# A shorter prologue for an attention and FFN kernel: unit 0 first, its first quad straight from SBUF, all FFN work inside the loop

## The chip, the core and the metric

The kernel runs on one core of a Trainium2 chip. The metric is the device time of one execution in microseconds (us), lower is better. PE is TensorE's matmul queue and PEld its weight loads, DVE is VectorE, ACT is ScalarE, POOL is GpSimd, SP is SyncE, which here only starts DMAs; SPq and ACTq are rows for the DMAs that SP and ACT issue.

## The reference

```python
xn = layernorm(x)                                  # x: 4 x 1024 x 128, all float32
qkv = (xn @ Wqkv.T + bqkv).reshape(B, S, 3, 16, 8) # 16 heads of 8 columns
q, k = rms_norm(q, qn_w), rms_norm(k, kn_w)        # over the 8 columns of a head
s = softmax(q @ k.T / sqrt(8)) @ v                 # per batch and head, S = 1024
s = s.reshape(B, S, 128) @ Wproj.T + bproj
gate, up = xn @ (w_gate / 127).T, xn @ (w_up / 127).T    # 128 -> 384
g = silu((silu(gate) * up) @ (w_down / 127).T)           # 384 -> 128
out = x + s * g
```

## The kernel before

The 4096 rows are cut into 8 **units** of 512 rows, two to a batch. One **body** of the loop does the attention of one unit: its 512 queries against the 1024 keys of its batch, in 32 **steps**, that is 4 **quads** of 4 heads with 8 key tiles each. A step has two **groups**; one `exp` on ACT (`probs<-scores`, 128x1024, L783) turns a group of scores into probabilities. In step n PE first weighs v with the probabilities of step n-1 (`weigh_v`, L690, 8 instructions, `heads_o<-probs,v_ring`), then makes the scores of step n+1 (`score_step`, L677), and then does the **jobs** that a table lists for the step. There are three banks of scores for the groups, so `score_step(n+1)` needs the first `exp` of step n done, and `weigh_v(n)` its second.

All jobs share one PSUM bank, `misc`: PE fills it, DVE empties it, and only then comes the next job. A *gate* or *up* job is a third of an FFN product (128x512, L559), *qkv* is one of four tiles (128x384, L545), a *down* step is one of four tiles of the last product (L567), *proj* (L575) is the output product of the unit before. Body i of before (i = 0 to 5) prepares unit i+2: gates in steps 4 to 6, qkv in 7 to 10, ups in 12, 14 and 16, down in 20, 22, 24 and 26; bodies 6 and 7 have proj alone. ACT adds a tanh over the gates and one over the result y.

DVE works strictly in the order of its code. For unit i+2 it normalises x, transposes it in 16 blocks of 32x32 columns, takes sums and the reciprocal roots (nine 128x128 instructions for three Newton steps), transposes k and q, weights them, and splits each float32 into a high and a low part. SP stores the parts to DRAM (`k_rows`, `q_rows`), each row twice, and loads them from there into `k_ring` and `q_ring`, a quad at a time. SP is strictly in order too: the loads of body i+1 stand behind the stores of unit i+2. DVE also takes the heads out of PSUM after each quad (`take_heads`), and PE can start the next quad's `weigh_v` only then (`o_free`); three sets of row statistics (`x_sums`, `x_rsqrt`) cover all later units and run in body 0.

Ahead of the loop a prologue computes q, k and v of units 0 and 1 and the whole FFN of both. It ends with `score_step(0, 0)`. `keep_warm` is a run of matmuls whose result nobody reads. A general path for large norm weights stands at the end and isn't taken with these inputs.

## Time and profile before

| | us |
|---|---|
| median of 3 runs | 591.44 |
| lowest and highest | 591.0 and 592.75 |
| the profiled execution | 592.06 |
| its span, first to last instruction | 590.3 |

The rows below are from this one execution, in us from the start of its span. The span divides into the prologue (to 56.18, the first `exp`), six bodies with preparation (about 67 each), two without, and a tail of some 12 us behind the last `exp`.

### The profile page before, as it was taken

The page shows a single profiled execution, that of the slowest core. Times are in us where ns is not written, and L with a number is a line of the kernel's source. Part 1 is how long each engine was busy: PE and PEld are TensorE (multiplying, and loading weights), DVE is VectorE, ACT ScalarE, POOL GpSimd, SP SyncE. Part 2 cuts the span into 40 slices and gives each one's busy share as a digit, 9 for nine tenths or more (in the row PEclk, how much of TensorE's full clock was granted, in tenths as well). Part 3 has the DMA queues.
Part 4 walks back from the last instruction along what each step waited for, and adds up shares of the span by engine and source line. Part 5 has one row for each costly group of instructions (what it writes and reads, how often), then busy time and mean ns, then how long its engine had stood idle before and what let it go on. Part 6 is the DMA issues. An engine that isn't in the chain of part 4 may idle for free.

```text
span 590.3 us, 9738 instructions
## 1 busy us (share of the span) xinstructions
PE 506.0 (86%) x3532; PEld 156.6 (27%) x3532; DVE 312.0 (53%) x840; ACT 497.0 (84%) x531; POOL 64.2 (11%) x161
## 2 busy tenths in 40 slices
PE   0969899989998899989998899989999888888883
PEld 0436222322222222322222222322232211121111
DVE  5886548785682738735593738736594200020002
ACT  0203799998999899998899899998999999999992
POOL 3540011000220011000130011000130000000000
PEclk9998999999999999999999999999999999999997
DMA  7038100420016200320016200230015300010000
GB/s 216 3 137 302 62 1 1 144 72 18 2 72 231 72 2 1 133 83 18 2 70 213 85 9 2 96 118 19 1 58 201 118 19 19 18 37 2 1 0 21
DMA packets 25698, 39.53 MB, mean 67 GB/s; under 512 B 2224, under 2 KB 11312, under 8 KB 25648
## 3 DMA queue, kind: packets, MB, share of 16 engines
q1 hardware_dynamic: 24064, 37.75, 18.8%
q10 hardware_dynamic: 1584, 1.12, 0.6%
q8 instruction: 29, 0.48, 0.3%
q14 instruction: 21, 0.17, 0.1%
HBM read 20.00 MB, written 18.87 MB: 66 GB/s over the span
## 4 chain that ended last, share of the span: by engine, by line
PE 45%; ACT 27%; DVE 13%; issue 12%; DVEq 1%; DMA 1%; ACTq 0%; POOL 0%
ACT probs L783 26%; PE heads_o L690 17%; PE scores L677 11%; PE misc L559 7%; PE misc L567 5%; DVE a_xT L859 4%; PE misc L545 4%; DVE a_xn L831 1%; DVE heads_t L958 1%; DVE post_room L954 1%; PE misc L575 1%; DVE post_room L973 1%; DMA norm_rows<-in_kn_w 1%; DVEq L864 0%; DVE rs_t L838 0%
## 5 line engine op out<-in xcount | busy, mean ns | idle before, releaser
L783 ACT ACTIVATE probs<-scores 128x1024 f32<-128x1024 f32 x512 | 480.0, 1054 | 37.5 <-PE scores L677 36.7
L690 PE MATMUL heads_o<-probs,v_ring 128*32 128x512 f32 x2048 | 272.8, 604 | 37.5 <-ACT probs L783 31.7
L677 PE MATMUL scores<-q_ring,k_ring 32*128 32x512 f32 x1024 | 129.5, 495 | 11.0 <-ACT probs L783 3.7
L677 PEld LDWEIGHTS scores<-q_ring,k_ring 32*128 32x128 f32 x1024 | 49.1, 181 | 229.2 <-ACT probs L783 201.4
L958 DVE STREAM_TRANSPOSE heads_t<-heads_o 128x512 f32<-128x512 f32 x32 | 22.9, 716 | 121.4 <-PE heads_o L690 121.4
L690 PEld LDWEIGHTS heads_o<-probs,v_ring 128*32 128x32 f32 x2048 | 40.7, 107 | 129.9 <-ACT probs L783 87.1
L859 DVE STREAM_TRANSPOSE a_full<-a_sq 32x128 f32<-32x128 f32 x192 | 58.0, 302 | 3.0
L559 PE MATMUL misc<-a_xT,w_ffn 128*128 128x512 f32 x72 | 40.5, 644 | 7.3 <-DVE post_room L973 5.3
L464 POOL TENSOR_TENSOR a_sq<-a_qk 128x1024 f32<-128x1024 f32 x6 | 11.4, 1895 | 248.5 <-DVE v_all L903 248.5
L567 PE MATMUL misc<-w_ffn,gate 128*128 128x128 f32 x192 | 31.4, 308 | 3.8 <-DVE gate L934 3.8
L489 POOL COPY v_ring<-v_all 128x32 f32<-128x32 f32 x128 | 22.5, 227 | 83.6 <-PE heads_o L690 77.6
L859 DVE STREAM_TRANSPOSE a_xT<-a_xn 32x128 f32<-32x128 f32 x96 | 29.0, 302 | 2.1 <-issue 0.5
L567 PEld LDWEIGHTS misc<-w_ffn,gate 128*128 128x128 f32 x192 | 26.0, 208 | 11.1 <-issue 6.4
L902 DVE TENSOR_TENSOR a_qk<-misc,bqkv_b 128x256 f32<-128x256 f32 x28 | 11.9, 425 | 29.1 <-PE misc L545 28.6
L545 PE MATMUL misc<-wqkv,a_xT 128*128 128x384 f32 x56 | 26.3, 552 | 0.5 <-DVE v_all L903 0.4
L911 DVE COPY gate<-misc 128x512 f32<-128x512 f32 x18 | 12.4, 690 | 21.6 <-PE misc L559 21.6
L472 POOL TENSOR_TENSOR a_sq<-a_qk,rs_y 128x512 f32<-128x512 f32 x14 | 18.1, 1312 | 45.4 <-DVEq L853 42.4
L942 DVE SCALAR_TENSOR_TENSOR g_all<-tanh_y,y 128x512 f32<-128x512 f32 x8 | 5.5, 692 | 25.5 <-ACT tanh_y L763 25.4
L755 ACT ACTIVATE tanh_gate<-scores 128x1536 f32<-128x1536 f32 x2 | 2.9, 1452 | 16.7 <-DVE gate L934 16.2
L838 DVE TENSOR_REDUCE rs_t<-a_sq 128x128 f32<-128x1024 f32 x7 | 8.5, 1220 | 12.5 <-POOL a_sq L464 12.1
L559 PEld LDWEIGHTS misc<-a_xT,w_ffn 128*128 128x128 f32 x72 | 10.7, 188 | 16.5 <-issue 8.1
L915 DVE SCALAR_TENSOR_TENSOR tanh_gate<-tanh_gate,gate 128x512 f32<-128x512 f32 x18 | 12.5, 693 | 2.8 <-issue 1.0
(87 smaller groups left out, 254.6 us busy)
## 6 DMA issues: line engine op xcount, KB each, us to landing
q_ring<-q_rows SPq DMA_DIRECT2D x32, 256.0 KB, 4.7
k_ring<-k_rows SPq DMA_DIRECT2D x16, 512.0 KB, 5.5
q_rows<-a_parts SPq DMA_DIRECT2D x14, 512.0 KB, 3.8
k_rows<-a_parts SPq DMA_DIRECT2D x14, 512.0 KB, 3.7
x_all<-in_x SPq DMA_DIRECT2D x8, 256.0 KB, 7.5
out<-joined_x SPq DMA_DIRECT2D x8, 256.0 KB, 2.3
k_rows<-post_room SPq DMA_DIRECT2D x2, 512.0 KB, 3.9
...
```

The costliest lines, as they stand in the source:

```text
L472: nc.gpsimd.tensor_tensor(ws.qkn[:, :, some].rearrange("p t (h d) -> p t h d", d=HD), heads, r.unsqueeze(3).broadcast_to(heads.shape), ALU ...
L489: move = nc.gpsimd.tensor_copy(v_ring[:, q, t, :, 0:HD], src.rearrange("p (h d) -> p h d", d=HD))
L545: last = nc.tensor.matmul(ws.bank[:, 0:3 * D], ws.xT[:, arg * P:(arg + 1) * P], wqkv[:], start=True, stop=True)
L559: nc.tensor.matmul(misc_ap, w, first_ws.xT, start=True, stop=True).then_inc(main.filled, 1)
L567: last = nc.tensor.matmul(misc[:, t * D:(t + 1) * D], gate[:, c, t * P:(t + 1) * P], w_ffn[:, 2, c * D:(c + 1) * D], start=c == 0, stop=c ...
L677: last = nc.tensor.matmul(scores[:, (g + j // 2) % SRING, j % 2, :], k_ring[rows, q, t * P:(t + 1) * P].bitcast(F32R), q_ring[rows, q, :]. ...
L690: last = nc.tensor.matmul(heads_o[j * VW:(j + 1) * VW, :], v_ring[:, q, t, j, :], probs[:, (2 * n + j // 2) % PRING, j % 2, :], start=t == ...
L783: nc.scalar.activation(probs[:, g % PRING, :, :], scores[:, (i * GROUPS + g) % SRING, :, :], ACT.Exp, scale=SCORE_SCALE).then_inc(probs_re ...
L859: nc.vector.transpose(out.rearrange("p (t s) -> p t s", t=T)[b:b + VW, :, a:a + VW], tiles[a:a + VW, :, b:b + VW])
L911: nc.vector.tensor_copy(gate[:, arg, :], misc_ap).then_inc(main.free, 1)
L915: nc.vector.scalar_tensor_tensor(tanh_gate[:, arg, :], tanh_gate[:, arg, :], 1.0, gate[:, arg, :], ALU.add, ALU.mult)
L958: return nc.vector.transpose(heads_t[:].rearrange("p b m -> p (b m)"), heads_o[:])
```

## The change

- **Prologue.** Units 0 and 1 are normalised one after the other on DVE and transposed by PE; ACT copies xT out of PSUM. Unit 0's four qkv tiles go to banks of their own, DVE takes them, ACT squares them. Unit 1's tiles get their bias from an added matmul with a row of ones, and ACT takes them. DVE does both units' norm products, one unit at a time. The FFN of both units is gone from the prologue, and so are q and k of unit 1 from there on.
- **First quad.** After the split of unit 0, SP (k) and ACT (q) copy 32 rows of the parts straight into every fourth row of the rings, eight DMAs of 64 KB. `score_step(0, 0)` waits for these. Unit 1's k of the first quad follows in four more; `score_step(4, 0)` waits for them. The other quads go through DRAM as before.
- **Loop.** Body i now does the FFN of unit i, in all eight bodies, and qkv of unit i+2 in bodies 0 to 5. Body 0 also turns k and q of unit 1 (steps 2 and 4). Jobs stand mostly in every second step. DVE's transposes are cut into four pieces of four blocks, one a step.
- **Buffers.** Two workspaces by the parity of the unit, xT in a ring of three; the normalised x of a unit lies in `g2_all` until g2 is written there.

```diff
-PREP_JOBS = [(7, "qkv", 0), (8, "qkv", 1), (9, "qkv", 2), (10, "qkv", 3)]
-FFN_JOBS = [(4, "gate", 0), (5, "gate", 1), (6, "gate", 2), (12, "up", 0), (14, "up", 1), (16, "up", 2),
-            (26, "down", 0)]
-DOWN_STEPS = {20: 0, 22: 1, 24: 2, 26: 3}
...
-X_STATS_STEPS = (26, 28, 29)
...
+class Plan:
+
+    def __init__(self, jobs, down_steps, gate_tanh, y_tanh, rms_steps=(), k_t=0, q_t=0, x_t=0):
...
+        self.k_split, self.q_split = k_t + 4, q_t + 4
...
+FIRST_PLAN = Plan([(2, "kT", 1), (4, "qT", 0)] + at_steps((6, 8, 10), GATES) + at_steps((12, 14, 16, 18), QKVS)
+                  + at_steps((20, 22, 24), UPS), (26, 28, 29, 30), 24, 63, (19, 20, 21), k_t=22, q_t=27, x_t=7)
+PREP_PLAN = Plan([(2, "proj", 0)] + at_steps((3, 13, 15), GATES) + at_steps((5, 7, 9, 11), QKVS)
+                 + at_steps((17, 19, 21), UPS), (23, 25, 27, 29), 33, 62, (12, 13, 14), k_t=16, q_t=21, x_t=1)
+LAST_PLAN = Plan([(2, "proj", 0)] + at_steps((4, 6, 8), GATES) + at_steps((11, 13, 15), UPS),
+                 (17, 19, 21, 23), 20, 50)
+FIRST_STATS_STEP = 5
+X_STATS_STEPS = (29, 30, 31)
...
+            def first_k(u, c):
+
+                for r in range(PARTS):
+                    sp.dma_start(k_ring[PARTS * c + r::PARTS * PARTS, 0, u * UNIT:(u + 1) * UNIT],
+                                 workspaces[u].parts[0:QUAD * HD, 1, c, :]).then_inc(kq_loaded[0], 16)
...
+                if i < UNITS - 2:
+                    store_k(i + 2)
+                    sp.wait_ge(q_stored, (i + 2) * Q_STORED)
+                    store_q(i + 2)
...
+            for t in range(T):
+                qkv(0, t, first_qkv[t]).then_inc(qkv0_filled, 1)
+            pe.wait_ge(xT_copied, 2)
+            pe.wait_ge(row_set, 1)
+            for t in range(T):
+                nc.tensor.matmul(second_qkv[t][:, 0:3 * D], ones_row[:], bqkv_b[0:1, :], start=True, stop=False)
+                qkv(1, t, second_qkv[t], start=False).then_inc(qkv1_filled, 1)
+            pe.wait_ge(qkv0_taken, T)
+            keep_warm(2, first_qkv[3])
+            pe.wait_ge(kn_ready, 1)
+            turn(0, 1, first_qkv[0]).then_inc(turned, 1)
+            pe.wait_ge(qn_ready, 1)
+            turn(0, 0, first_qkv[1]).then_inc(turned, 1)
+            keep_warm(6, first_qkv[3])
...
                 if n == 0 and i == 0:
-                    pe.wait_ge(second.free, N_SECOND)
-                if t == 0:
-                    pe.wait_ge(kq_loaded[q], kq_landed(i))
+                    pe.wait_ge(weighted0, 2)
+                    pe.wait_ge(qkv1_taken, T)
+                    pe.wait_ge(kq_loaded[0], (FIRST_DMAS - PARTS * PARTS) * 16)
+                elif t == 0 or n == T and i == 0:
+                    pe.wait_ge(kq_loaded[q], kq_landed(q, i))
...
+            norm(1, first_ws).then_inc(kn_ready, 1)
+            norm(0, first_ws).then_inc(qn_ready, 1)
+            bound_weights()
+            dve.wait_ge(weighted0, 1)
+            split(1, first_ws, k_high, k_split)
+            dve.wait_ge(weighted0, 2)
+            split(0, first_ws, q_high, q_split)
+            dve.wait_ge(qkv1_taken, T)
+            sum_squares(second_ws)
+            for piece in (1, 2, 3, 4):
+                rms(piece, second_ws)
+            norm(1, second_ws).then_inc(kn_ready, 1)
+            norm(0, second_ws).then_inc(qn_ready, 1)
...
+                    if i > 0 and n == 1:
+                        gate_of_y(i - 1)
...
+                    if prep and plan.x_t <= n < plan.x_t + 4:
+                        transposed_x(i + 2, n - plan.x_t)
...
+                    if prep and plan.q_t <= n < plan.q_t + 4:
+                        transposed_qk(0, i + 2, n - plan.q_t)
+                    elif prep and n == plan.q_split:
+                        split_transposed(0, i + 2, q_stored, (i + 1) * Q_STORED, q_split)
+                    if i == 0 and n in X_STATS_STEPS:
```

How this moves instructions shows at three places. The first is DVE at the end of body 0, steps 24 to 31 before (q transposed, heads of quad 2, split of q of unit 2, y of unit 2, statistics):

```order
L859 STREAM_TRANSPOSE a_full<-a_sq 32x4x32 x15
L958 STREAM_TRANSPOSE heads_t<-heads_o 128x512 [waits probs_used]
L963 RECIPROCAL denom_r<-heads_t 128x16
L965 TENSOR_TENSOR post_room<-heads_t,denom_r 128x16x8
L875 TENSOR_SCALAR a_full<-a_full,norm_w 128x512
L889 TENSOR_SCALAR a_parts<-a_full 128x512 [waits q_stored]
L894 TENSOR_TENSOR a_parts<-a_full,a_parts 128x512
L921 COPY y<-misc 128x512 [waits filled]
L813 BN_STATS stats<-x_all 128x6 x10
L816 BN_AGGR mv<-stats 128x2 x10
```

and the same engine now, steps 27 to 31:

```order
L888 STREAM_TRANSPOSE a_full<-a_sq 32x4x32 x11
L823 BN_STATS stats<-x_all 128x6 x10
L826 BN_AGGR mv<-stats 128x2 x10
L969 COPY y<-misc 128x512 [waits filled]
L888 STREAM_TRANSPOSE a_full<-a_sq 32x4x32 x4
L823 BN_STATS stats<-x_all 128x6 x10
L826 BN_AGGR mv<-stats 128x2 x10
L908 TENSOR_SCALAR a_full<-a_full,norm_w 128x512
L920 TENSOR_SCALAR a_parts<-a_full 128x512 [waits kq_loaded0,q_stored]
L925 TENSOR_TENSOR a_parts<-a_full,a_parts 128x512
L833 TENSOR_SCALAR rs_x<-mv 128x20
```

Both long statistics and y's copy now stand ahead of the split of q of unit 2; before, they stood behind it. The second place is SP at the passage from body 0 to body 1, before:

```order
L345 DMA q_rows<-a_parts 256x1x512 [waits q_split]
L345 DMA q_rows<-a_parts 256x1x512
L356 DMA q_ring<-q_rows 128x512 [waits q_stored,probs_used,k_stored,b_q_stored]
L356 DMA q_ring<-q_rows 128x512 [waits probs_used] x3
L374 DMA out<-joined_x 128x4x128 [waits out_ready]
```

and now:

```order
L340 DMA q_rows<-a_parts 256x1x512 [waits q_split,q_stored]
L340 DMA q_rows<-a_parts 256x1x512
L351 DMA q_ring<-q_rows 128x512 [waits probs_used,q_stored,k_stored]
L351 DMA q_ring<-q_rows 128x512 [waits probs_used] x3
L368 DMA out<-joined_x 128x4x128 [waits out_ready]
```

This order is kept: the loads of q for body 1 stand behind the stores of unit 2's q. The third is DVE at the start of body 1, before (heads of the last quad, then x of unit 3, then the output of unit 0):

```order
L954 STREAM_TRANSPOSE post_room<-post_room 128x512
L831 TENSOR_SCALAR a_xn<-x_all,mv,ln_r 128x128 x4
L859 STREAM_TRANSPOSE a_xT<-a_xn 32x4x32 x16
L973 TENSOR_TENSOR post_room<-misc,bproj_b 128x512 [waits filled]
L979 SCALAR_TENSOR_TENSOR post_room<-post_room,g_all 128x512
L984 TENSOR_TENSOR joined_x<-post_room,x_all 128x512 [waits out_stored]
L911 COPY gate<-misc 128x512 [waits filled] x3
```

and now:

```order
L987 STREAM_TRANSPOSE post_room<-post_room 128x512
L841 TENSOR_SCALAR g_all<-x_all,mv,ln_r 128x128 x4
L975 SCALAR_TENSOR_TENSOR g_all<-tanh_y,y 128x512 [waits y_tanh_done]
L888 STREAM_TRANSPOSE xT_ring<-g_all 32x4x32 x4
L1006 TENSOR_TENSOR post_room<-misc,bproj_b 128x512 [waits filled]
L1012 SCALAR_TENSOR_TENSOR post_room<-post_room,g_all 128x512
L1017 TENSOR_TENSOR joined_x<-post_room,x_all 128x512 [waits out_stored]
L888 STREAM_TRANSPOSE xT_ring<-g_all 32x4x32 x4
L959 COPY gate<-misc 128x512 [waits filled]
L888 STREAM_TRANSPOSE xT_ring<-g_all 32x4x32 x8
L931 TENSOR_TENSOR b_qk<-misc,bqkv_b 128x256 [waits filled]
```

The same work stands there, with the join pulled ahead of three quarters of the transposes, and y's last product (L975) moved in from the end of the body before. The qkv jobs of PE wait for the last of the 16 blocks.

## Rows read from the trace of the kernel before

**Rows 1.** The page's busy times: us, share of the span, instructions.

```profile
PE 506.0 (86%) x3532; PEld 156.6 (27%) x3532; DVE 312.0 (53%) x840; ACT 497.0 (84%) x531; POOL 64.2 (11%) x161
```

**Rows 2.** Timeline of ACT, body 1, prologue's end: start, us, engine, line, idle before.

```profile
56.18 3.78 ACT L783 ACTIVATE probs<-scores 128x1024 f32<-128x1024 f32 x4 [5.46 <-PE scores L677]
...
152.04 3.78 ACT L783 ACTIVATE probs<-scores 128x1024 f32<-128x1024 f32 x4 [0.34 <-PE scores L677]
156.17 3.78 ACT L783 ACTIVATE probs<-scores 128x1024 f32<-128x1024 f32 x4 [0.34 <-PE scores L677]
...
172.09 3.78 ACT L783 ACTIVATE probs<-scores 128x1024 f32<-128x1024 f32 x4 [0.24 <-PE scores L677]
176.02 3.78 ACT L783 ACTIVATE probs<-scores 128x1024 f32<-128x1024 f32 x4 [0.16 <-PE scores L677]
...
467.72 12.95 ACT L783 ACTIVATE probs<-scores 128x1024 f32<-128x1024 f32 x14 [0.46 <-PE scores L677]
```

**Rows 3.** Timeline of ACT, the tanh of y near the end of bodies 0 and 1.

```profile
120.56 0.65 ACT L763 ACTIVATE tanh_y<-y 128x512 f32<-128x512 f32 x1
...
187.53 0.65 ACT L763 ACTIVATE tanh_y<-y 128x512 f32<-128x512 f32 x1
```

**Rows 4.** Timeline of PE, body 1: a job, and the weighing in two steps.

```profile
153.55 1.13 PE L559 MATMUL misc<-a_xT,w_ffn 128*128 128x512 f32 x2
154.61 1.06 PE L690 MATMUL heads_o<-probs,v_ring 128*32 128x512 f32 x8
...
156.04 1.06 PE L690 MATMUL heads_o<-probs,v_ring 128*32 128x512 f32 x8
```

**Rows 5.** Timeline of the prologue, all engines.

```profile
6.99 1.64 DVE L813 BATCH_NORM_STATS2 stats<-x_all 128x6 f32<-128x128 f32 x8
...
12.35 1.11 DVE L831 TENSOR_SCALAR a_xn<-x_all,mv,ln_r 128x128 f32<-128x128 f32 x4
...
15.36 3.13 POOL L460 TENSOR_SCALAR w_ffn<-probs 128x1152 f32<-128x1152 int32 x1 [9.95 <-DMA bproj_b<-in_bproj]
...
15.55 1.65 PE L545 MATMUL misc<-wqkv,a_xT 128*128 128x384 f32 x2
...
16.31 1.95 DVE L1075 TENSOR_TENSOR norm_w<-norm_w,shrink 128x1 f32<-128x1 f32 x1
...
20.47 0.91 PE L545 MATMUL misc<-wqkv,a_xT 128*128 128x384 f32 x2
...
24.80 1.22 DVE L838 TENSOR_REDUCE rs_t<-a_sq 128x128 f32<-128x1024 f32 x1 [0.48 <-ACT a_sq L749]
...
41.12 0.69 DVE L894 TENSOR_TENSOR a_parts<-a_full,a_parts 128x512 f32<-128x512 f32 x1
...
43.84 5.49 PE L567 MATMUL misc<-w_ffn,gate 128*128 128x128 f32 x24 [3.78 <-DVE gate L934]
```

**Rows 6.** Windows with the granted clock (third figure from the right).

```profile
42.00:44.00 2.00, 0.16 (x1) 0.16 (x1) 1.79 (x3) 0.11 (x1) 0.00 (x0) 0.67 1.01 372
44.00:46.00 2.00, 2.00 (x10) 2.00 (x11) 0.63 (x1) 1.34 (x1) 0.00 (x0) 0.50 1.04 382
```

**Rows 7.** Timeline of DVE, body 1: transposing x, and one Newton instruction.

```profile
129.38 5.04 DVE L859 STREAM_TRANSPOSE a_xT<-a_xn 32x128 f32<-32x128 f32 x16
...
157.23 0.29 DVE L804 TENSOR_TENSOR rs_t<-rs_t,rs_x 128x128 f32<-128x128 f32 x1
```

**Rows 8.** Timeline of DVE, end of body 0: a set of statistics.

```profile
116.09 2.02 DVE L813 BATCH_NORM_STATS2 stats<-x_all 128x6 f32<-128x128 f32 x10
118.18 0.77 DVE L816 BATCH_NORM_AGGREGATE mv<-stats 128x2 f32<-128x6 f32 x10
```

**Rows 9.** Timeline of SP's queue, end of body 0.

```profile
113.74 1.22 SPq L345 DMA_DIRECT2D q_rows<-a_parts  x2
```

**Rows 10.** The tile q_ring from 100 to 135: its four loads.

```profile
DMA to landing us min/median/max: 2.8/4.2/4.8
```

**Rows 11.** The page's DMA issues: count, KB, median us to landing.

```profile
out<-joined_x SPq DMA_DIRECT2D x8, 256.0 KB, 2.3
```

More of the change, by code:

```diff
@@ L553, in ffn_job, with turn, qkv @@
-            def ffn_job(name, arg, i, jobs):
-                need(pe, main.free, jobs.free(name, arg))
-                if (name, arg) == ("gate", 0):
-                    pe.wait_ge(xT_ready, i + 1)
+            def turn(u, m, bank):
+                return transposed(bank, [workspaces[u].qkn[:, t, m * D:(m + 1) * D] for t in range(T)])
+            def qkv(u, t, bank, start=True):
+                return nc.tensor.matmul(bank[:, 0:3 * D], xT_ring[:, u % 3, t * P:(t + 1) * P], wqkv[:],
+                                        start=start, stop=True)
@@ new lines, in turn_job, with qkv_job, ffn_job @@
+            def turn_job(name, m, jobs):
+                need(pe, free, jobs.free(name, m))
+                pe.wait_ge(kn_ready if m else qn_ready, 2)
+                turn(1, m, misc_ap).then_inc(filled, 1)
+            def qkv_job(t, u, jobs):
+                need(pe, free, jobs.free("qkv", t))
+                if t == 0:
+                    pe.wait_ge(xT_ready, u - 1)
+                qkv(u, t, misc_ap).then_inc(filled, 1)
+            def ffn_job(name, arg, u, jobs):
+                need(pe, free, jobs.free(name, arg))
+                if (name, arg) == ("gate", 0) and u == 0:
+                    pe.wait_ge(w_ready, 1)
@@ new lines, in split, with turn_job @@
+            def split(m, ws, high, done):
+                dve.drain()
+                high_part(m, ws).then_inc(high, 1)
+                dve.drain()
+                low_part(m, ws).then_inc(done, 1)
+            def turn_job(name, m, jobs):
+                ws = workspaces[1]
+                dve.wait_ge(filled, jobs.filled(name, m))
+                nc.vector.tensor_scalar(ws.full[:, m, :], misc_ap, norm_w[:, m:m + 1], None, ALU.mult
+                                        ).then_inc(free, 1)
+                split(m, ws, (q_high, k_high)[m], (q_split, k_split)[m])
```

715 lines of the change are left out of this document (326 added, 389 removed).

## The prediction

> **What bounds the kernel now.** The busy times come first [rows 1]: PE 86% and ACT 84%, too close to name one, so the loop has to be read by steps. In a stretch without jobs ACT sets the pace: 14 `exp` back to back take 12.95 us with the last one's 1.03, so 0.917 each and 3.67 for two steps [rows 2]. PE needs 1.43 a step from one weighing to the next when nothing holds it, and an FFN job adds 1.06 [rows 4]. Two steps with one FFN job take 4.13 on ACT's rows (152.04 to 156.17), two with a down 3.93 (172.09 to 176.02) [rows 2]: the job makes the next scores late, and nothing buffers more than a step. So an isolated FFN job costs 0.45 and an isolated down or qkv 0.26 (a qkv pair of instructions is 0.91, a little under the FFN pair). Where jobs stand in consecutive steps PE is the bound and each costs its whole overhang: 1.43 + 1.06 - 1.84 = 0.65, or 0.43 for qkv. A body with preparation lasts 187.53 - 120.56 = 66.97 [rows 3]; one without is 64 x 0.917 = 58.7 plus 0.57 for the late scores behind proj (the 0.46 before 467.72 and the last `exp`'s overlap of 0.11), 59.3. The first `exp` starts at 56.18 [rows 2]. With body 0 at 68.6 (to 124.8, from the tanh at 120.56 and four more `exp`; PE waits there once for x), five bodies at 66.97, two at 59.4 and a tail of 11.8 the sum is 56.2 + 68.6 + 334.9 + 118.8 + 11.8 = 590.3, the span.
>
> **Prologue, what is gained.** I follow the chain for unit 0. DVE can start its statistics by 6.99 or up to 1.6 earlier, since the norm bound's small instructions ahead of them have moved: first normalised tile at 11.2 instead of 12.35 [rows 5]. Four PE transposes and ACT's copy of 512 columns (0.65, as the tanh in rows 3) bring qkv to 13.7. The first pair of matmuls took 1.65 and a later one 0.91 [rows 5], so the four tiles take about 4.5: 18.2. DVE takes the last in two instructions of 256 and 128 columns (0.75, an estimate from 0.69 for 512 [rows 5] and 0.29 for 128 [rows 7]), ACT squares it (0.45, from 0.65 for 512 [rows 3]), the last quarter of the sum is 0.4 (1.22 for all [rows 5]): 19.9. Three small instructions (0.92) and nine Newton ones of 0.29, 0.366 apart [rows 7], give 24.2; two products of 0.69 + 0.08 [rows 5] 25.7. The norm bound follows on DVE (1.9): 27.7. PE has meanwhile eight matmul pairs for unit 1 and two of `keep_warm`, so it turns k at 26.8 and q at 27.4; ACT weights q at 27.8 to 28.4. DVE's two splits, four instructions of 0.43 to 0.69 with waits, end at 30.5. ACT issues four DMAs, the last at 31.1. Their landing is in no row of this size between these places: from below the 2.3 of a store of 256 KB [rows 11], from above the 4.8 of a load that runs behind two stores [rows 10], because SP issues four stores of 512 KB at that moment. I take 3.3, near the lower, as only 64 KB are moved. Scores at 34.4, first `exp` at **35.0** against 56.18: **-21.2** (33.5 to 38.5 with the bounds, and the DVE takes delayed or not).
>
> On that last point the row is the 1-column product at 16.31, which took 1.95 while POOL's scaling of the weights ran from 15.36 for 3.13 [rows 5]. The Trainium skill (SBUF — State Buffer, "Who interferes with whom") says that a DVE instruction with two SBUF inputs waits for a GpSimd one that reads SBUF, and one with a single SBUF input doesn't; the row agrees with the first half. By it the takes, with one input in PSUM, are free, and without it they would come up to 2 us later.
>
> **Body 0, what is given back: +20.2.** (a) *Unit 1's k.* After 30.5 DVE does unit 1's sums, roots and products: 1.3 + 0.9 + 3.3 + 0.8 = 6.3, k ready at 36.8. PE turns it in step 2, behind the scores of step 3, from 40.25 (35.0 and two steps and more) to 40.9; weighting, high and low part take 2.1 (to 43.0), the DMA issues end at 43.9 and land by 45.9. `score_step(4)` could have gone at 41.9. ACT idles **4.1**. (b) *The clock.* Before, PE had no matmul for 3.78 us ahead of 43.84 [rows 5], and the granted clock was 0.67 of full speed in 42 to 44 and 0.50, the 1.2 GHz level, in 44 to 46 [rows 6]. A wait of 4.0 in (a) is of that size; at half speed the next two steps take 2 x 2.86 and a turn of 1.26: **+2.5** (0 or 2.5). (c) *DVE's queue.* Behind the split of q of unit 1 (53.4) stand the statistics of unit 2 (1.45 + 12 x 0.24) and its normalisation (1.15); the gate copy of step 6 is at 59.6 instead of 56, and the first heads are out at 61.7 instead of 59. ACT's groups 12 to 27 take 18.75 us instead of 14.7, tanh included: **+4.1**. (d) From group 28 (72.1) to 63: 36 x 0.917 = 33.0, three qkv 0.8, three ups 1.35, one down 0.3, three in a row 1.2, tanh of y 0.5, and two waits for DVE: the heads of quad 2, which stand behind up 1, the k pieces and the roots, cost some 1.6, and y's copy behind ten statistics (2.02 + 0.77 [rows 8]) 1.3. That ends at 112.3. (e) *The passage to body 1.* SP loads q for body 1 only behind the stores of unit 2's q, and these wait for its split in step 31. On DVE there stand in one unbroken row from the roots at 91.9: up 1, half the k pieces, heads, up 2, two k pieces, split of k, three q pieces, statistics, y, a q piece, statistics, split of q. That is 1.45 + 2.5 + 1.5 + 1.45 + 2.5 + 1.8 + 3.8 + 2.9 + 0.7 + 1.3 + 2.9 + 1.8 = 24.6 (16 blocks are 5.04 [rows 7]), so the split ends at 116.6. SP's two issues take 1.22 [rows 9] and the load behind them 4.8 [rows 10]: 122.7. PE would have wanted these scores at 110. ACT idles **11.5**; first `exp` of body 1 at 123.8. Body 0 lasts 88.8 against 68.6. Even with no backlog on DVE this can't vanish: y's copy needs the down of step 30, and behind it come 0.7 + 1.3 + 2.9 + 1.8, then 1.2 + 4.8, so 12 us where one step of 1.8 is spare. These 12 us without a matmul also drop the clock: **+2.1** in body 1 (0 to 2.5).
>
> **Bodies 1 to 5: +1.7 each, +8.5.** By the prices above, after: proj 0.57, gate 0 right behind it 0.63, 0.8 for the last three qkv, two gates 0.9, three ups 1.35, four downs 1.04, tanh 1.37 and 0.52 = 7.2 (from start to next start a gate tanh takes 1.37, since its end overlaps the next `exp`, and one of y 0.52). Before, with gates and qkv in a row but gate tanh covered by them, the same count gives 8.1. But DVE is in the way. From the heads (1.1 behind the last weighing) it has 2.1 of heads, 1.2 of normalising, 0.8 of y (new here), 5.04 of pieces, 2.2 of join and 0.7 of gate copy ahead of the last block: done at 13.1 from the body's start, while PE asks for qkv 0 at 11.6: some 2.0 on ACT. The gate tanh now waits for a copy that stands behind the roots (0.5), and the heads of quad 2 come 0.9 late behind q pieces. 7.2 + 2.0 + 0.5 + 0.7 = 10.4 against 8.1: +2.3, and with none of DVE's waits -0.9. I take 1.7, nearer the upper, since two of the three waits are under 1 us and within what I can misplace.
>
> **Bodies 6 and 7: +5.6 each, +11.2.** They get the FFN that the prologue loses: six FFN jobs 2.7, four downs 1.04, the two tanh 1.37 + 0.52. All prices are rows of body 1, and ACT, the bound there, has no idle time to give.
>
> **Sum.** -21.2 + 20.2 + 2.1 + 8.5 + 11.2 = +20.8. The profiled execution (592.06, span 590.3) would be 612.9; it is 0.6 above the median of 591.44, so the median becomes **612.2**.
>
> **Rivals.**
> *Lighter, 603, 25%.* The clock stays up in (a) (-2.5), and half of DVE's waits in bodies 1 to 5 are hidden (-1.3 x 5): -9. For it: those waits are differences of long sums. Against: three independent queues would all have to be shorter.
> *Heavier, 618, 16%.* The 64 KB copies take as long as loads behind stores do, and the four stores of 512 KB are in their way: start at 38.5 and unit 1's k later by 2. For it: landings spread from 2.8 to 4.8 in four loads [rows 10]. The Trainium skill (DMA: Bandwidth & Descriptors, "Anatomy of one DMA") gives about 2.0 us fixed plus the bytes at 436 GB/s for another way of issuing, an estimate of 2.2 for 64 KB; by it the start would be at 33.9 and the sum about 611, and no row of before has such a copy.
> *DVE keeps pace, 586, faster than before, 9%.* One mechanism: DVE's instructions overlap more than single rows show, so that it is never the late one. Then the passage costs nothing (-11.5 - 2.1) and bodies 1 to 5 get shorter by 0.9 each instead of longer by 1.7 (-13): 612.2 - 26.6 = 586. It decides where the split of q of unit 2 ends 12 us sooner than I have it, at 104.6. Against it is the order alone: y's copy in step 30 stands ahead of that split.
> *It doesn't start earlier, 623, 3%.* Some chain I don't see (POOL's copies of v, the takes of unit 1 by ACT) holds the first scores to 45.
> The forecast itself, 608 to 616, has 45%; 2% is left for about no change.
>
> **The numbers.** The likeliest case gives 612.2. A range from 600 to 620 takes in forecast, lighter case and most of the heavier one. Faster by over 0.3%, which is about what a measurement of this kernel can tell from no change: 0.09; within it 0.02; slower 0.89.
>
> **What would show it.** First `exp` at 33.5 to 38.5. A gap of about 4 on ACT behind the eighth `exp`, with k_ring's load as its releaser, and a clock of 0.5 behind it. A gap of 11 to 12 before body 1's first `exp`, with SP's stores of q ahead of the load. In bodies 1 to 5 a wait of PE's qkv (L535) for the last block of transposes, period 68 to 69.5. Bodies 6 and 7 at 64.9 each. If the gap before body 1 is under 4, my reading of DVE's order is wrong; if the last two bodies are under 62, the price of a job is.

## The result, and the profile after

The kernel after takes **628.65 us** (median of 4 runs, 626.44 to 634.07) against 592.02 before (591.0 to 592.75, 4 runs): a ratio of 1.064, 95% interval 1.058 to 1.070. It is slower, as forecast, but by 37 us where 21 were forecast, and the range ended at 620. The profiled execution was the longest of its kernel: 634.07, span 632.3.

The page of the kernel after: busy times (us, share of the span, instructions), then DVE's busy tenths and the granted clock in 40 slices.

```profile
span 632.3 us, 9813 instructions
...
PE 527.2 (83%) x3536; PEld 158.9 (25%) x3536; DVE 316.5 (50%) x859; ACT 506.7 (80%) x549; POOL 53.8 (9%) x156
...
DVE  4835448744582746744573736745573321132212
...
PEclk9968797869999998999999998999989999999997
```

ACT's busy time has grown by 9.7 [rows 1], with 18 instructions more; PE's has grown by 21.2, though it has only four more to do: the same instructions run for part of the time at 1.2 GHz. ACT's timeline, with start, duration, and the idle time before it with its releaser, gives the terms one by one:

```profile
35.95 3.87 ACT L793 ACTIVATE probs<-scores 128x1024 f32<-128x1024 f32 x4 [8.78 <-PE scores L661]
...
49.97 1.94 ACT L793 ACTIVATE probs<-scores 128x1024 f32<-128x1024 f32 x2 [4.89 <-PE scores L661]
...
66.35 1.94 ACT L793 ACTIVATE probs<-scores 128x1024 f32<-128x1024 f32 x2 [3.64 <-PE scores L661]
...
104.23 1.94 ACT L793 ACTIVATE probs<-scores 128x1024 f32<-128x1024 f32 x2 [3.92 <-PE scores L661]
...
117.32 0.63 ACT L740 ACTIVATE tanh_y<-y 128x512 f32<-128x512 f32 x1 [0.56 <-DVE y L969]
117.85 1.01 ACT L793 ACTIVATE probs<-scores 128x1024 f32<-128x1024 f32 x1
129.73 1.94 ACT L793 ACTIVATE probs<-scores 128x1024 f32<-128x1024 f32 x2 [10.87 <-PE scores L661]
...
273.13 0.65 ACT L740 ACTIVATE tanh_y<-y 128x512 f32<-128x512 f32 x1
...
291.79 3.77 ACT L793 ACTIVATE probs<-scores 128x1024 f32<-128x1024 f32 x4 [2.13 <-PE scores L661]
...
311.97 1.48 ACT L736 ACTIVATE tanh_gate<-gate 128x1536 f32<-128x1536 f32 x1 [1.06 <-DVE gate L959]
...
320.14 3.77 ACT L793 ACTIVATE probs<-scores 128x1024 f32<-128x1024 f32 x4 [2.04 <-PE scores L661]
...
344.93 0.65 ACT L740 ACTIVATE tanh_y<-y 128x512 f32<-128x512 f32 x1
...
498.22 3.77 ACT L793 ACTIVATE probs<-scores 128x1024 f32<-128x1024 f32 x4 [0.46 <-PE scores L661]
...
563.23 3.77 ACT L793 ACTIVATE probs<-scores 128x1024 f32<-128x1024 f32 x4 [0.46 <-PE scores L661]
```

In units of the span, before in brackets: the first `exp` is at 35.95 (56.18 [rows 2]), -20.2. Body 0 lasts 93.8 (68.6), +25.2. The five bodies with a full preparation together lose 25.7: the period is 71.5 to 71.8 from one tanh of y to the next (66.97 [rows 3]), and body 1 has 2.8 more. Bodies 6 and 7, now 65.01 each by the last two rows, give +11.4. The sum is 42.1, beside 42.0 between the spans (632.3 - 590.3).

The passage to body 1, on PE, DVE and SP's queue:

```profile
116.59 0.69 DVE L969 COPY y<-misc 128x512 f32<-128x512 f32 x1 [1.65 <-PE misc L565]
...
118.65 2.03 DVE L823 BATCH_NORM_STATS2 stats<-x_all 128x6 f32<-128x128 f32 x10
...
122.74 0.69 DVE L925 TENSOR_TENSOR a_parts<-a_full,a_parts 128x512 f32<-128x512 f32 x1
...
123.50 1.20 SPq L340 DMA_DIRECT2D q_rows<-a_parts  x2
124.82 2.36 SPq L351 DMA_DIRECT2D q_ring<-q_rows  x3
...
128.88 0.80 PE L661 MATMUL scores<-q_ring,k_ring 32*128 32x512 f32 x4 [11.33 <-DMA q_ring<-q_rows]
```

That is the row which the prediction described: PE waits 11.33, and ACT is idle for 10.87 where 11.5 were forecast. What it did not describe is behind the gate tanh of bodies 1 to 5. First PE there in body 2, then windows with the granted clock (third figure from the right; 1.00 is 2.4 GHz, 0.50 is 1.2):

```profile
239.89 0.51 PE L661 MATMUL scores<-q_ring,k_ring 32*128 32x512 f32 x4
242.69 1.06 PE L677 MATMUL heads_o<-probs,v_ring 128*32 128x512 f32 x8 [2.29 <-ACT probs L793]
243.68 0.50 PE L661 MATMUL scores<-q_ring,k_ring 32*128 32x512 f32 x4
244.12 2.07 PE L557 MATMUL misc<-xT_ring,w_ffn 128*128 128x512 f32 x2
246.12 1.73 PE L677 MATMUL heads_o<-probs,v_ring 128*32 128x512 f32 x8
```
```profile
242.00:244.00 2.00, 1.31 (x12) 0.38 (x12) 1.03 (x4) 2.00 (x3) 0.00 (x0) 1.00 0.00 0
244.00:246.00 2.00, 2.00 (x6) 0.50 (x2) 0.00 (x0) 2.00 (x3) 0.00 (x0) 0.52 0.00 0
246.00:248.00 2.00, 2.00 (x13) 0.39 (x12) 1.67 (x3) 0.20 (x1) 0.00 (x0) 0.62 0.00 0
```

PE pauses 2.29 us, resumes at full speed, and a microsecond later its clock is at half: the up job takes 2.07 instead of 1.12, a weighing up to 1.73 instead of 1.06, and ACT then misses 2.14 (at 248.34). It is so once in each of the five bodies, 2.04 to 2.16 on ACT.

### The profile page after: what moved, and what is told of

It reads as the page before. It is cut to its first block, busy times and chain, and to the rows that moved or that the text cites. A ratio compares the mean times of both kernels' runs of the same rounds, so it can differ in the third digit from the quotient of the medians.

```text
span 632.3 us, 9813 instructions
## 1 busy us (share of the span) xinstructions
PE 527.2 (83%) x3536; PEld 158.9 (25%) x3536; DVE 316.5 (50%) x859; ACT 506.7 (80%) x549; POOL 53.8 (9%) x156
## 4 chain that ended last, share of the span: by engine, by line
PE 45%; DVE 19%; ACT 18%; issue 9%; DVEq 3%; DMA 2%; POOL 2%; ACTq 1%; SPq 1%
PE heads_o L677 19%; ACT probs L793 18%; PE scores L661 11%; PE misc L557 6%; PE misc L565 4%; PE misc L535 3%; DVE xT_ring L888 3%; DVE gate L959 2%; DVE heads_t L991 1%; DVEq L894 1%; DVE rs_t L814 1%; DVE rs_t L848 1%; POOL b_sq L456 1%; PE misc L573 1%; DVE rs_y L816 1%
## 5 line engine op out<-in xcount | busy, mean ns | idle before, releaser
L677 PE MATMUL heads_o<-probs,v_ring 128*32 128x512 f32 x2048 | 284.8, 629 | 36.9 <-ACT probs L793 24.9
L661 PE MATMUL scores<-q_ring,k_ring 32*128 32x512 f32 x1024 | 133.4, 510 | 38.8 <-DMA q_ring<-q_rows 11.3
L557 PE MATMUL misc<-xT_ring,w_ffn 128*128 128x512 f32 x96 | 59.1, 700 | 1.2 <-DVE gate L959 1.2
L991 DVE STREAM_TRANSPOSE heads_t<-heads_o 128x512 f32<-128x512 f32 x32 | 22.9, 716 | 59.7 <-PE heads_o L677 59.6
L888 DVE STREAM_TRANSPOSE a_full<-a_sq 32x128 f32<-32x128 f32 x96 | 29.0, 302 | 1.9 <-POOL a_sq L465 0.2
L888 DVE STREAM_TRANSPOSE xT_ring<-g_all 32x128 f32<-32x128 f32 x96 | 29.0, 303 | 1.8
L888 DVE STREAM_TRANSPOSE b_full<-b_sq 32x128 f32<-32x128 f32 x96 | 29.0, 302 | 1.7
L535 PE MATMUL misc<-wqkv,xT_ring 128*128 128x384 f32 x50 | 22.7, 535 | 8.2 <-DVEq L894 8.2
L456 POOL TENSOR_TENSOR b_sq<-b_qk 128x1024 f32<-128x1024 f32 x3 | 5.7, 1893 | 183.5 <-DVE v_all L932 183.5
L931 DVE TENSOR_TENSOR a_qk<-misc,bqkv_b 128x256 f32<-128x256 f32 x12 | 5.1, 425 | 28.2 <-PE misc L535 28.1
L557 PEld LDWEIGHTS misc<-xT_ring,w_ffn 128*128 128x128 f32 x96 | 15.3, 200 | 13.4 <-issue 11.4
L966 DVE SCALAR_TENSOR_TENSOR gate<-tanh_gate,misc 128x512 f32<-128x512 f32 x24 | 16.5, 688 | 1.8
```

The costliest lines, as they stand in the source:

```text
L535: return nc.tensor.matmul(bank[:, 0:3 * D], xT_ring[:, u % 3, t * P:(t + 1) * P], wqkv[:], start=start, stop=True)
L557: nc.tensor.matmul(misc_ap, w, xT_ring[:, u % 3, :], start=True, stop=True).then_inc(filled, 1)
L661: last = nc.tensor.matmul(scores[:, (g + j // 2) % SRING, j % 2, :], k_ring[rows, q, t * P:(t + 1) * P].bitcast(F32R), q_ring[rows, q, :]. ...
L677: last = nc.tensor.matmul(heads_o[j * VW:(j + 1) * VW, :], v_ring[:, q, t, j, :], probs[:, (2 * n + j // 2) % PRING, j % 2, :], start=t == ...
L888: nc.vector.transpose(out.rearrange("p (t s) -> p t s", t=T)[b:b + VW, :, a:a + VW], tiles[a:a + VW, :, b:b + VW])
L966: nc.vector.scalar_tensor_tensor(gate[:, arg, :], tanh_gate[:, arg, :], 0.5, misc_ap, ALU.mult, ALU.mult).then_inc(free, 1)
```

## The experiments

Each is an edit of the kernel after, with the rest unchanged, unless it says otherwise. Ratios are to runs of the kernel before on the same chip; its medians were 591.4 to 592.0, so gains in microseconds against the kernel after hold to about half a microsecond on that account.

**The passage and DVE's row, three runs.** `q_load_ahead`, on SP:

```
     if i > 0:
-        load_quads(i, range(QUADS))
+        load_quads(i, range(3 if i == 1 else 0, QUADS))
...
         sp.wait_ge(q_stored, (i + 2) * Q_STORED)
+        if i == 0:
+            load_quads(1, range(3))
         store_q(i + 2)
```

> SP alone is changed: the first three quads' loads of q for body 1, whose rows (unit 1's q) have been in DRAM since early in body 0, go ahead of the store of unit 2's q instead of behind it. No DVE, PE or ACT instruction moves. Theory 'queue order': the wait of 11.33 us before body 1's first scores goes, because it was only SP's order that tied the load to a split at 123.4. What is late next is on DVE: the heads of quad 3 stand behind that split and behind the twelve small instructions of x's statistics (to 126.5), so PE's first weighing of body 1 starts at about 127.3 and its third scores at 128.4; ACT has then done four exp of body 1 (3.7 us). The gap shrinks from 10.9 to about 6.5: 4 to 5 us faster, and 1 to 3 more if the clock falls less: 621 to 625 against 628.7. Rival 'DVE backlog': the gap is DVE's lateness in full, and wherever the load stands PE waits as long: within 1.5 us of 628.7, with the same 11 us idle on PE, now released by DVE.

Measured: 625.01 (623.84 to 628.03), ratio 1.059 [1.055, 1.062]. At the slow end of what was expected, and with the wait that was named as the next one:

```profile
116.68 1.07 PE L679 MATMUL heads_o<-probs,v_ring 128*32 128x512 f32 x8 [0.92 <-ACT probs L795]
117.67 0.50 PE L663 MATMUL scores<-q_ring,k_ring 32*128 32x512 f32 x4
125.14 1.94 PE L679 MATMUL heads_o<-probs,v_ring 128*32 128x512 f32 x8 [6.97 <-DVE heads_t L993]
```

The scores of body 1 no longer wait for q. PE gets one step further and waits 6.97 us for the heads of quad 3, behind the same split. `stats_early`, on DVE: `x_sums`, `x_rsqrt` and `norm_x` of unit 2 go ahead of `run_bodies`, the sums and roots of units 3 to 7 into step 2 of body 0.

> DVE alone is changed, in body 0: the statistics and the normalisation of unit 2 go ahead of the loop, where DVE was idle for 7.9 us (35.8 to 43.7), and those of units 3 to 7 into step 2, where it was idle for 7.6 us (45.8 to 53.4); nothing of them is left in steps 5 and 29 to 31. Theory 'queue order': the first gate copy comes 5 us sooner (60.95 to about 56) and the heads of quad 0 are no longer late, so ACT's gap of 3.6 at 66.35 goes and with it a fall of the clock, -4 to -6; in the passage only what stands behind y's copy counts, one statistics block of 2.9, so the wait before body 1 shrinks from 11.3 to 8.4 and no further, -3. Together 7 to 9 us faster: 620 to 622. Rival 'DVE backlog': the whole 8.6 us of statistics leave the row ahead of the split, so the passage alone gives back 5.8 or more, and the whole 10 to 12: 617 to 619.

Measured: 623.29 (622.34 to 629.39), ratio 1.057 [1.052, 1.063], 5.4 faster in the medians where 7 to 9 were expected. By the rows it is 9.2 (the tanh of y of body 1 at 192.41 instead of 201.65; the profiled run of the kernel after was its longest). The gap of 3.64 at 66.35 is gone, and PE's wait before body 1 is 8.6 instead of 11.3, as 'queue order' had it: the rival's 5.8 there are excluded.

> Both changes: the load of q ahead of the store on SP and the statistics early on DVE. Theory 'queue order': the passage is then free: the heads of quad 3 are out at about 120.5 against 117.5 wanted, which two steps of probabilities in hand nearly hide; the gap before or just behind body 1's start is 0 to 2 us, and the clock doesn't fall to half there. Against the kernel after: -4 to -6 for steps 6 to 9, -10 for the passage, -2.5 for the clock in body 1: 610 to 613. Rival 'DVE backlog': the two changes attack the same wait, and together give no more than the early statistics alone.

Measured: 614.82 (613.75 to 616.29), ratio 1.040 [1.038, 1.043], slower than the 610 to 613 expected. Together they gain 13.8, apart 3.6 and 5.4: each alone leaves the other's wait. ACT around the start of body 1 (113.4) now:

```profile
112.48 4.66 ACT L795 ACTIVATE probs<-scores 128x1024 f32<-128x1024 f32 x5
117.58 3.77 ACT L795 ACTIVATE probs<-scores 128x1024 f32<-128x1024 f32 x4 [0.43 <-PE scores L663]
```

The 11 us are gone there, so both halves of the reading hold: the load was tied to the split by SP's order alone, and DVE's row was what made that late. Inside body 1 ACT then waits 3.00 at 130.99, behind PE's wait of 1.68 for its first qkv and a fall of the clock (0.59 in 128 to 130); in the kernel after it waits 1.61 there.

**The clock, four runs.** `warm_tanh` and `warm_pauses` add matmuls without use on PE behind the scores, which wait only for the gate copy, so that they start no sooner than DVE has read the bank (`warm_tanh` has them in step 16 alone):

```
+    if plan is PREP_PLAN and n in (4, 16):
+        pe.wait_ge(free, jobs.filled("gate", 0 if n == 4 else HC - 1))
+        keep_warm(2, misc_ap)
```

> PE alone is changed: in bodies 1 to 5, step 16, behind the scores, two matmul calls without use (identity by wqkv into the misc bank, 0.91 us each, waiting for the copy of gate 2) run while ACT does the gate tanh; PE was idle for 2.29 us there. Nothing waits for them and the real instructions keep their order. Theory 'clock': the pause of 2.3 us is what lets the granted clock fall to 0.76 to 0.81 behind it (the up job took 2.07 instead of 1.12), so without a pause the up job is back at 1.1, ACT's gap of 2.1 at 248.3 goes, and each of five bodies gets 2 us shorter: 10 us faster, 618 to 619, period 69.4 instead of 71.5. Rival 'DVE and jobs': the extra 4.6 us of the period are waits for DVE and the prices of isolated jobs, the lower clock is only a sign of them: no change or, as the extra matmuls must be done too, 0 to 3 us slower.

Measured: 628.13 (626.64 to 628.4), ratio 1.062 [1.059, 1.064]: half a microsecond instead of ten. By the total the theory had fallen. The rows say otherwise. In body 2, of period 69.87, the clock is full throughout. In bodies 3 to 5 the fall has moved to the other pause, ahead of the first qkv:

```profile
283.55 1.62 PE L535 MATMUL misc<-wqkv,xT_ring 128*128 128x384 f32 x2 [1.94 <-DVEq L897]
```
```profile
238.00:240.00 2.00, 1.57 (x13) 0.52 (x14) 0.79 (x3) 2.00 (x4) 0.00 (x0) 1.00 0.00 0
...
282.00:284.00 2.00, 0.45 (x1) 0.48 (x2) 1.32 (x5) 1.79 (x2) 0.00 (x0) 0.80 0.00 0
284.00:286.00 2.00, 2.00 (x10) 0.22 (x9) 0.62 (x2) 0.00 (x0) 0.00 (x0) 0.50 0.00 0
```

In the kernel after, the same qkv (289.43) ran at full speed behind 1.95 us of waiting, and the clock fell 26 us later. So the total hid a fall that had gone and another that had come. That the dummies moved it isn't shown: in `stores_later` below, which has none, the fall of body 3 stands at this qkv too (282 to 288).

> The run warm_tanh removed the fall of the clock behind the gate tanh, and bodies 1 and 2 became shorter; but in bodies 3 to 5 the clock fell at another pause of PE, the 1.6 to 1.9 us before the first qkv, and the period stayed 71.5. So here both pauses get the matmuls without use: two calls in step 4, behind the scores, and two in step 16. Theory 'clock at any pause': no fall is left in bodies 1 to 5, every period is 69.4 to 69.9 (71.5 less 2.0, plus up to 0.2 for the dummies that overhang); five bodies give 8 to 10 us: 619 to 621 against 628.7. Rival 'a fall comes anyway': the clock falls once a body wherever PE is stretched a little, and filling two pauses moves it to a third one: periods of 71.5 again, 626 to 629.

Measured: 625.15 (621.5 to 625.54), ratio 1.055 [1.052, 1.059]. No window of bodies 1 to 5 is below full clock behind the passage, and the periods are 70.1 to 70.5. That is 1.3 to 1.4 a body instead of the 2 expected. Five of these make 6.7, of which the medians show 3.5, and 8 to 10 were expected; the difference isn't explained by the rows.

What a body lasts with neither a fall nor a dummy stands in body 5 of `stats_early`, where no window between 382 and 614 is below full clock. ACT, then PE:

```profile
407.20 0.65 ACT L740 ACTIVATE tanh_y<-y 128x512 f32<-128x512 f32 x1
...
477.04 0.65 ACT L740 ACTIVATE tanh_y<-y 128x512 f32<-128x512 f32 x1
```
```profile
423.13 0.88 PE L535 MATMUL misc<-wqkv,xT_ring 128*128 128x384 f32 x2 [1.58 <-DVEq L894]
...
448.21 1.06 PE L677 MATMUL heads_o<-probs,v_ring 128*32 128x512 f32 x8 [2.30 <-ACT probs L793]
```

Both pauses are there, and the period is 69.84. So a fall costs a body 1.6, the dummies of `warm_pauses` took back 0.3 of it, and such a pause can be followed by a fall but need not be.

`warm_start` has six more calls before the first scores and five before those of step 4.

> Matmuls without use in PE's two long waits at the start: six more calls (0.78 us each) before the first scores, where PE waited 5.2 us for q, and five before the scores of step 4, where it waited 4.6 for unit 1's k. No other instruction moves. Theory 'clock': the loop starts at full speed; steps 0 to 3 are shorter, k of unit 1 is turned 1 to 1.5 us sooner, and the scores of steps 4 and 5 don't run at 1.2 GHz: 2 to 4 us faster, 625 to 627. Rival: these steps wait for k's way through DVE and the DMA whatever PE's speed, and the clock costs nothing there: within 1 of 628.7.

Measured: 626.91 (625.97 to 631.66), ratio 1.062 [1.058, 1.067]: 1.7 faster, between the two. The wait for k stays 4.57 (4.89): the clock's low stretch there lay mostly under it.

`warm_all` fills all of these, the wait for the heads of quad 2, and the passage (14 calls).

> How much of the miss is the clock, in one run: the kernel after with matmuls without use in PE's pauses, at the start (six calls before the first scores, five before the scores of step 4), in body 0's step 24 (three, ahead of up 2, where PE waits for the heads of quad 2), in the passage to body 1 (14 calls, 0.78 each, for a wait of 11.3), and in steps 4 and 16 of bodies 1 to 5. All real instructions keep their order and what they wait for. Theory 'the clock is the missed term': no fall from the start to the end of body 5 except at the heads of quad 0; 1.4 a body in bodies 1 to 5 (as in warm_pauses), 2.5 in body 1 behind the passage, 2 behind the heads of quad 2, 2 at the start: 12 to 15 us faster, 614 to 617, which is what the prediction's sum gave plus the 0.7 a body of DVE's waits at their upper bound. Rival 'the waits are': filling the pauses lets the waits stand, and the total moves by the 3.5 of warm_pauses and little more: 622 to 625.

Measured: 619.65 (616.65 to 622.64), ratio 1.047 [1.043, 1.051], mean granted clock 0.987 against 0.944: 9.0 faster, between the theories, whose gap it splits. The clock costs the kernel after 9 us where its pauses could be filled. What is left in its profile, ahead of the last microseconds, is a fall at the heads of quad 0 (58 to 64), which has no dummies, and two short ones (124, 564). The passage still shows 10.93 of idle ACT: a dummy keeps the clock, not the data.

**Steps and prices, two runs.** `prep_as_before` changes the table for bodies 1 to 5 alone:

```
-PREP_PLAN = Plan([(2, "proj", 0)] + at_steps((3, 13, 15), GATES) + at_steps((5, 7, 9, 11), QKVS)
-                 + at_steps((17, 19, 21), UPS), (23, 25, 27, 29), 33, 62, (12, 13, 14), k_t=16, q_t=21, x_t=1)
+PREP_PLAN = Plan([(2, "proj", 0)] + at_steps((4, 5, 6), GATES) + at_steps((7, 8, 9, 10), QKVS)
+                 + at_steps((12, 14, 16), UPS), (20, 22, 24, 26), 16, 60, (11, 12, 13), k_t=15, q_t=21, x_t=1)
```

> Only the table of steps for bodies 1 to 5 is changed, to the steps of the kernel before: gates in steps 4 to 6, qkv in 7 to 10, the gate tanh at group 16, ups at 12, 14 and 16, downs at 20 to 26, y's tanh at group 60. The work is the same. The first qkv comes two steps later than DVE's last block of transposes, and the gate tanh falls where PE is behind ACT, so both pauses should go with real work in them. Theory 'clock at any pause': period 67.0 to 68.0 in all five bodies (66.97 before, and 0.8 of DVE's y product is new), 18 to 21 us faster: 608 to 611. Rival 'the FFN beside its own unit is dearer': the extra 4.6 a body come with the new work in a body, not with where it stands, and the period stays above 70: 621 or more.

Measured: 609.58 (608.99 to 611.42), ratio 1.032 [1.030, 1.034], 19.1 faster, periods 67.2 to 67.9. ACT in body 2:

```profile
211.90 1.49 ACT L736 ACTIVATE tanh_gate<-gate 128x1536 f32<-128x1536 f32 x1
213.27 5.86 ACT L793 ACTIVATE probs<-scores 128x1024 f32<-128x1024 f32 x6
...
235.24 7.44 ACT L793 ACTIVATE probs<-scores 128x1024 f32<-128x1024 f32 x8 [1.50 <-PE scores L661]
```

The tanh waits for nothing, since ACT reaches it while PE is behind with jobs in consecutive steps. The prediction had priced jobs in a row as the dearer layout; they are also the one that leaves PE no pause. No window from 132 to 598 is below full clock. So neither the FFN beside its own unit nor y's product of 0.8 on DVE costs a body much.

> The FFN of units 6 and 7 is left out (their gate and up and down jobs, both tanh and the product of y), so those rows of the output are not the reference's. By the prices of the prediction an FFN costs 5.6 in a body without preparation: 11.2 for both, 617.4 against 628.7, and the two bodies last 59.3 each. Rival: ACT alone bounds these bodies and hides part of the jobs, or the clock falls more often with less work on PE: less than 8 us faster.

Measured: 620.47 (615.25 to 622.11), ratio 1.046 [1.041, 1.051], 8.2 by the medians, of which each kernel's runs spread over 7. The rows are sharper: one body without FFN lasts 59.2 (498.18 to 557.41 on ACT) against 65.01, so 5.8 each, beside the 5.6 of the prediction.

**The stores beside the small copies.** `stores_later` issues `store_k(0)` and `store_q(0)` behind `first_k(1, 1)`.

> SP alone: the four stores of unit 0's k and q (512 KB each) are issued behind unit 1's direct copies to k_ring instead of ahead of the wait for them, so no store of SP is under way while ACT's and SP's direct copies of unit 0 land. Theory 'the small copies are slow by themselves': the last q copy is issued at about 31 and the first scores come at 34.9 to 35.2 as in the kernel after (35.10): within 1.5 of 628.7. Rival 'the stores are in their way' (the prediction's heavier case): the first scores come 1.5 to 2.5 us sooner, near 33. A later load of quads 1 to 3 could cost something at step 8: a wait of PE for k_ring there would be its sign.

Measured: 628.11 (625.6 to 629.84), ratio 1.063 [1.061, 1.066]. PE's first scores came at 33.47 instead of 35.10, though the last copy was issued 0.4 later (end of issue 31.85 against 31.43). So the landing took 1.6 instead of 3.7, and the rival is right on the mechanism. The total didn't move by more than the runs spread (625.6 to 629.84). The sign that was named for a cost of the move is there, a wait of PE at step 8 for a load behind the moved stores:

```profile
59.42 0.51 PE L661 MATMUL scores<-q_ring,k_ring 32*128 32x512 f32 x4 [3.08 <-DMA q_ring<-q_rows]
```

How the 1.6 gained and this wait add up isn't settled by this pair.

**Putting it together, four runs.** `all_ahead` is `both_early` with the table of `prep_as_before`. `first_too` adds a new table for body 0 and spreads the statistics (unit 2's in step 1 of body 0, those of unit i+3 in step 27 of body i):

```
-FIRST_PLAN = Plan([(2, "kT", 1), (4, "qT", 0)] + at_steps((6, 8, 10), GATES) + at_steps((12, 14, 16, 18), QKVS)
-                  + at_steps((20, 22, 24), UPS), (26, 28, 29, 30), 24, 63, (19, 20, 21), k_t=22, q_t=27, x_t=7)
+FIRST_PLAN = Plan([(0, "kT", 1), (2, "qT", 0)] + at_steps((5, 6, 7), GATES) + at_steps((8, 9, 10, 11), QKVS)
+                  + at_steps((13, 15, 17), UPS), (20, 22, 24, 26), 18, 60, (12, 13, 14), k_t=15, q_t=21, x_t=4)
```

> Three measured changes in one kernel: the load of q ahead of the store on SP and the statistics early on DVE (614.8 together), and the steps of the kernel before for bodies 1 to 5 (-19.1 alone). Theory: the three act in different places (passage and body 0; bodies 1 to 5) and add up: 595 to 597, one body in preparation at 67.0 to 67.6, so 0.6 to 0.9% above the kernel before. What is left above it is body 0 (77 against 68.6) and the two FFN in bodies 6 and 7 (11.2), against 20 us won by the prologue. Rival: part of either gain was the same clock falls counted twice: 600 or more.

Measured: 595.23 (593.15 to 596.6), ratio 1.008 [1.006, 1.010]. Expected 595 to 597: the parts add up.

> On top of it body 0 gets a new table: the turn of unit 1's k in step 0 and of its q in step 2 (2 and 4), unit 2's statistics and normalisation in step 1, gates in 5 to 7, qkv in 8 to 11, ups at 13, 15, 17, downs at 20 to 26, gate tanh at group 18, y's at 60, the k blocks from step 15 and the q blocks from 21; and the statistics of unit i+3 stand in step 27 of body i, those of four tiles each. Theory: PE turns k at 38 instead of 43, so the wait for unit 1's k shrinks from 4.6 to about 1 (-3); the heads of quad 2 are no longer behind a row of DVE work, so the gap of 4 at 99.7 goes with its fall of the clock (-3.5): body 0 at 70 to 71, 588 to 591 in all, at or just below the kernel before. Rival: body 0 has the work of unit 1's turn, of unit 2's preparation and of unit 0's FFN on top of each other, and PE, bound in consecutive steps, gives nothing back: 594 or more.

Measured: 591.05 (588.51 to 592.62, 10 runs), ratio 0.999 [0.997, 1.000]. Level with the kernel before; PE waits 1.01 for unit 1's k instead of 4.63. Its largest new gap has a cause of its own. DVE, then POOL and PE:

```profile
76.00 1.61 DVE L965 SCALAR_TENSOR_TENSOR tanh_gate<-tanh_gate,gate 128x512 f32<-128x512 f32 x1 [0.18 <-issue]
...
78.29 1.24 DVE L890 STREAM_TRANSPOSE a_full<-a_sq 32x128 f32<-32x128 f32 x4
79.54 0.72 DVE L993 STREAM_TRANSPOSE heads_t<-heads_o 128x512 f32<-128x512 f32 x1
```
```profile
75.99 2.55 POOL L467 TENSOR_TENSOR a_sq<-a_qk,rs_y 128x512 f32<-128x512 f32 x2 [7.07 <-DVEq L877]
...
80.36 1.94 PE L679 MATMUL heads_o<-probs,v_ring 128*32 128x512 f32 x8 [4.31 <-DVE heads_t L993]
```

The first piece of k, four blocks in 1.24, stands ahead of the heads of quad 1. The expectation has it wait for POOL; the rows don't show that, since DVE isn't idle ahead of 78.29. What they show of POOL is the product at 76.00, which takes 1.61 instead of 0.69 beside POOL's. `blocks_behind` moves the piece one step (`k_t=16` for 15 in both tables).

> One number against first_too, in the tables of body 0 and of bodies 1 to 5: the blocks of k start in step 16, behind the heads of quad 1, and not in step 15 ahead of them. In first_too DVE reaches the first block at 78.29 because POOL's product of k must be done first, and the heads of quad 1 stand behind it: PE waits 4.31 at 80.36, the clock falls to half, ACT loses 5.04 and 1.86; in the bodies after it ACT loses 2.14 at the same step. Theory: the heads come as soon as their weighing is done and the wait goes: -5 to -6 in body 0 and -1.5 to -2 in each of five bodies: 575 to 580, against 591.6 before. Rival: the wait for POOL only moves behind the heads and comes back at the next job (up 2 or the heads of quad 2): 587 to 591.

Measured: **583.77** (583.3 to 584.04), ratio 0.986 [0.984, 0.989]. The theory had the direction and 7.3 us; 11 to 16 were expected. DVE now:

```profile
74.15 0.69 DVE L965 SCALAR_TENSOR_TENSOR tanh_gate<-tanh_gate,gate 128x512 f32<-128x512 f32 x1 [0.18 <-issue]
...
75.52 0.71 DVE L993 STREAM_TRANSPOSE heads_t<-heads_o 128x512 f32<-128x512 f32 x1
```

From the start of the product to the heads it takes 1.37 instead of 3.54. Of these 2.17 the blocks are 1.24, and 0.92 is the product, which takes 0.69 though POOL's begins beside it (74.14) as in `first_too`; the edit doesn't touch that. PE's wait there is 2.13 instead of 4.31, since the heads of quad 1 still stand behind the roots and up 1, and the clock still falls (76 to 83). The later bodies are at 66.1 instead of 67.2, which is most of the gain.

> The same with unit 0's four stores issued behind unit 1's direct copies. In stores_later the first scores came at 33.47 instead of 35.10, but its total didn't change. Theory: there the 1.6 us were lost again in the waits of body 0 (unit 1's k, the clock, the passage); here body 0 has less of those, so 1 to 2 us show: 1 to 2 faster than blocks_behind. Rival: quads 1 to 3 then come late for step 8, and it is the same or slower.

Measured: 586.81 (585.64 to 587.32), ratio 0.991 [0.989, 0.993]: slower by 3.0, the rival. The first `exp` is at 33.93 instead of 35.51, and at step 8 PE waits for a load behind the moved stores:

```profile
56.05 0.80 PE L663 MATMUL scores<-q_ring,k_ring 32*128 32x512 f32 x4 [4.15 <-DMA q_ring<-q_rows]
```

## Why the prediction was wrong in size and right in direction

Right: the start of the first `exp` (35.95, I had 35.0) and its gain (-20.2 for -21.2); the wait for unit 1's k (4.89 for 4.1); the gate copy of step 6 (60.95 for 59.6); DVE's long row (idle 1.65 in it, ahead of y's copy) and the passage (10.87 for 11.5); the wait of PE's first qkv for the last blocks of x; bodies 6 and 7 (+11.4 for +11.2). The size of the passage is in part luck, for both of its ends came some 7 us late: the split ended at 123.4 where I had 116.6, and PE was ready for the scores at 117.5 where I had 110. None of the rivals came. *DVE keeps pace* decided at a split that ends at 104.6; it ended at 123.4. *Heavier* was right about the stores, by 0.4 us of landing only, since I had taken 3.3 where 3.67 were measured.

Wrong, by 16.4 us in the medians, and by 21.2 in the profiled execution, the longest of its kernel (42.0 between the spans, 20.8 forecast). The rows are from that execution:

1. **The clock, priced at two places for 4.6 us.** It fell at the ones I named, and also before the first scores, behind the heads of quads 0 and 2, and once in each of bodies 1 to 5, where I had priced it at nothing. In bodies 1 to 5 that is 1.6 each, 8 in all. In body 0, group 28 stands 40.6 behind the first `exp`, and I had 37.1 with 2.5 of clock in it. `warm_start`, by matmuls without use alone, has 36.0 there, and no window from 42 to 96 below full clock. So the clock takes up to 4.6 of these, 2.1 more than I had, and 1.4 are left for DVE and the rest; five other kernels with the same body 0 have 38.4 to 40.8. From group 28 to body 1 another 1.5 are missing, with the fall behind the heads of quad 2 among them. In the medians `warm_all` shows 9.0 for all that could be filled, 4.4 more than I had.
2. **Bodies 1 to 5, "I take 1.7, nearer the upper".** Without a fall the period is 69.84 (`stats_early`), so DVE's waits and the layout cost 2.9, above the end of +2.3 that I had worked out. The gate tanh waits 1.06 for its copy, which I had at 0.5, and the bound was taken below its upper end. Over five bodies that is (2.9 - 1.7) x 5 = 6.
3. The rest is 1.0 at the start, 0.7 in body 1 behind the passage (2.8 for 2.1), 0.3 in body 3 and 0.2 in the last two. With 8 + 3.5 + 1.5 + 6 the sum is the 21.2 to be explained. The median of the kernel after is 5.4 below this execution; which of the terms are smaller in the other runs isn't known, for they have no rows.

And one sentence was wrong as it stood: "Even with no backlog on DVE this can't vanish". It holds only while SP keeps its order. The load fetches unit 1's q, which was split 68 us before (`b_parts`, at 55.4). I had followed the chain to the queue and taken the queue's order for a dependence.

The mechanism of item 1 was in the rows of before, behind a pause of 3.8 [rows 5, 6], and I priced it for pauses of that size alone. Behind PE's waits of 1.6 to 2.3 us the clock fell too, if not behind each, and the same weighing took 1.94 at 1.2 GHz and 1.06 at 2.4. The Trainium skill (TensorE: Matmul & The Clock Gate, "A second HAM failure mode: psum-queue depth-cycling") tells of a kernel in which PE idles only briefly between groups of matmuls, but often, and its clock goes up and down; the traces agree with it, and I had not weighed it.

Open: why, of two pauses in a body (1.6 to 1.95, and 2.3), now the second, now the first and in body 5 of `stats_early` neither was followed by a fall. Where the fall sits differs from one kernel to the next, and the spread of the runs of one kernel goes with it (634.07 at a mean clock of 0.944, 626.44 at 0.957).
